# Attention block with a 4-bit feed-forward network: another order of the dequantising passes, head and token normalisations and tail

### What does this kernel compute?

```python
def _layernorm(x, axis=-1, eps=1e-05):
    m = jnp.mean(x, axis=axis, keepdims=True)
    v = jnp.var(x, axis=axis, keepdims=True)
    return (x - m) / jnp.sqrt(v + eps)

# attention: x (8, 256, 512), 32 heads of 16
q, k, v = (x @ W.T + b for each, as (b, h, l, hd))
scores = jnp.einsum('bhqd,bhkd->bhqk', q, k) / math.sqrt(hd)
att = jax.nn.softmax(jnp.where(causal, scores, -jnp.inf), axis=-1)
out = jnp.einsum('bhqk,bhkd->bhqd', att, v) @ Wo.T + bo
x = _layernorm(x + out)

# feed-forward, M = 1792; a weight is NF4_CODE[q] * absmax of its block of 64
Wg, Wu, Wd = (dequant_nf4(q, absmax) for gate, up, down)
h = jax.nn.silu(x @ Wg.T) * (x @ Wu.T)
x = _layernorm(x + h @ Wd.T)
```

### Which lines change?

- Units: tile 0 is dequantised in two quarters and a half, the last tile in three thirds (gate, up, down).
- The buffers for chain A and for the scales are rings by tile instead of by unit, so that three whole tiles are in flight even where a tile is cut.
- ScalarE's passes are interleaved: the next unit's first bends stand between the later bends of this one. Each bend has its own semaphore.
- For units 10, 13 and 16 (whole tiles 5, 8 and 11) chain B's bend is computed on VectorE, by a multiply-add ("line") and a maximum with the scaled value ("fold").
- The `FILLS` lists are new.
- The first query weights and inputs are loaded in alternating halves.
- The head normalisation is split in two functions, with one fill ahead of the last one and none inside it; a layernorm's Newton step is prepared beside the root, and of its three small steps behind the root two are left. The root of the last two layernorms is a Sqrt on ScalarE and a reciprocal on VectorE.
- The transposed tokens are copied in halves out of two banks.
- The last four tiles' down products of the second token tile are held back, and run in two column halves into banks of their own; of the first token tile only the last one is held back. The last layernorm takes its statistics by halves.

```diff
 TILE = 3 * D
 HALVED = 4
-UNITS = [(tile, n * TILE // 2, TILE // 2) for tile in range(HALVED) for n in range(2)]
-UNITS += [(tile, 0, TILE) for tile in range(HALVED, MT)]
+UNITS = [(0, 0, TILE // 4), (0, TILE // 4, TILE // 4), (0, TILE // 2, TILE // 2)]
+UNITS += [(tile, n * TILE // 2, TILE // 2) for tile in range(1, HALVED) for n in range(2)]
+UNITS += [(tile, 0, TILE) for tile in range(HALVED, MT - 1)]
+UNITS += [(MT - 1, n * D, D) for n in range(3)]
+BENT_BY_DVE = (10, 13, 16)
+BENDS = ("a", 0), ("b", 0), ("a", 1), ("a", 2), ("a", 3)
 SIDES = 3
 LOADED = 3
-HELD = 3
-HIDDEN = HELD + 2
+HELD = 1, 4
+HIDDEN = HELD[1] + 2
 
 
...
     def act_steps(self):
-        return [(u, *bend) for u in range(len(UNITS)) for bend in self.BENDS]
+
+        steps = [(0, "a", 0), (0, "b", 0)]
+        for u in range(len(UNITS)):
+            steps += [(u, "a", 1), (u + 1, "a", 0), (u, "a", 2), (u + 1, "b", 0), (u, "a", 3)]
+        return [(u, chain, n) for u, chain, n in steps
+                if u < len(UNITS) and (chain == "a" or u not in BENT_BY_DVE)]
 
     def dve_steps(self):
-        return [(u, step) for u in range(len(UNITS)) for step in ("clamp", "join", "scale")]
-
-    def bends(self, u, chain, n):
-
-        return len(self.BENDS) * u + self.BENDS.index((chain, n)) + 1
+        return [(u, step) for u in range(len(UNITS))
+                for step in (("line", "fold") if u in BENT_BY_DVE else ()) + ("clamp", "join", "scale")]
...
     def aside(self, u):
-        return self.side[:, u % SIDES, 0:UNITS[u][2]]
+        tile, start, width = UNITS[u]
+        return self.side[:, tile % SIDES, start:start + width]
+
+    def factors(self, u):
+        tile, start, width = UNITS[u]
+        return self.scales[:, tile % LOADED, start:start + width]
...
+        if tile >= LOADED:
+            sp.wait_ge(self.scaled, last_unit(tile - LOADED, start + width) + 1)
...
-            if chain == "a" and u >= SIDES:
-                act.wait_ge(self.joined, u - SIDES + 1)
+            if chain == "a" and UNITS[u][0] >= SIDES:
+                tile, start, width = UNITS[u]
+                act.wait_ge(self.joined, last_unit(tile - SIDES, start + width) + 1)
             if chain == "b":
-                act.wait_ge(self.bent, self.bends(u, "a", 0))
+                act.wait_ge(self.bent["a", 0], u + 1)
...
     def dve_step(self, dve, u, step):
         to, aside = self.place(u), self.aside(u)
-        if step == "clamp":
-            dve.wait_ge(self.bent, self.bends(u, "a", len(CHAIN_A) - 1))
+        scale, bias, slope = CHAIN_B[0]
+        folds = sum(of <= u for of in BENT_BY_DVE)
+        if step == "line":
+            dve.wait_ge(self.bent["a", 0], u + 1)
+            self.nc.vector.tensor_scalar(to, to.bitcast(I32), scale, bias, ALU.mult, ALU.add).then_inc(self.lined, 1)
+        elif step == "fold":
+            dve.wait_ge(self.lined, folds)
+            self.nc.vector.scalar_tensor_tensor(to, to, slope, to, ALU.mult, ALU.max).then_inc(self.folded, 1)
+        elif step == "clamp":
+            dve.wait_ge(self.bent["a", len(CHAIN_A) - 1], u + 1)
             self.nc.vector.tensor_scalar(aside, aside, *CLAMP, ALU.max, ALU.min).then_inc(self.clamped, 1)
         elif step == "join":
             dve.wait_ge(self.clamped, u + 1)
+            if u in BENT_BY_DVE:
+                dve.wait_ge(self.folded, folds)
+            else:
+                dve.wait_ge(self.bent["b", 0], u + 1 - folds)
             self.nc.vector.scalar_tensor_tensor(to, to, FLOOR, aside, ALU.max, ALU.add).then_inc(self.joined, 1)
         else:
             dve.wait_ge(self.joined, u + 1)
-            dve.wait_ge(self.scales_loaded[u % LOADED], 16 * (u // LOADED + 1))
-            self.nc.vector.scalar_tensor_tensor(to, to, OFFSET, self.scales[:, u % LOADED, 0:UNITS[u][2]], ALU.subtract,
-                                           ALU.mult, reverse0=True).then_inc(self.scaled, 1)
+            dve.wait_ge(self.scales_loaded[u], 16)
+            self.nc.vector.scalar_tensor_tensor(to, to, OFFSET, self.factors(u), ALU.subtract, ALU.mult,
+                                                reverse0=True).then_inc(self.scaled, 1)
...
     'act': [
-        19, 5, 5, 6, 4, 1, 2, 1, 8, 2, 1, 2, 5, 2, 3, 2, 5, 3, 5, 2, 3, 4, 0, 0,
+        22, 5, 7, 6, 5, 0, 1, 1, 7, 2, 0, 1, 4, 4, 2, 3, 7, 0, 7, 0, 3, 6, 9, 0,
     ],
     'dve': [
-        0, 0, 0, 0, 0, 1, 0, 0, 0, 1, 0, 0, 0, 0, 0, 0, 0, 0, 1, 2, 0, 0, 0, 3, 0, 0, 0, 3, 0, 0, 0, 0, 3, 0,
-        0, 0, 2, 1, 0, 1, 2, 0, 0, 0, 1, 0, 0, 2, 0, 1, 2, 0, 6, 3, 0, 1, 3, 4, 3, 0, 2, 5, 1, 0,
+        0, 0, 0, 0, 1, 1, 0, 0, 0, 2, 0, 0, 0, 0, 0, 0, 1, 0, 2, 0, 0, 0, 0, 1, 0, 0, 0, 3, 0, 0, 0, 0, 5, 0,
+        0, 1, 0, 1, 1, 1, 1, 1, 4, 0, 3, 3, 2, 4, 2, 4, 4, 0, 5, 1, 5, 2, 4, 4,
...
@@ -263,38 +290,43 @@
                 f, which = divmod(n, 2)
                 sp.dma_start(wqk[:, f, which], w_qk[f, which]).then_inc(wqk_loaded[n], 16)
 
-            load_wqk(0)
-            for half in range(2):
+            def load_first(half):
                 ks = slice(KT // 2 * half, KT // 2 * (half + 1))
+                sp.dma_start(wqk[:, 0, 0, ks], w_qk[0, 0, :, ks]).then_inc(first_loaded[half], 16)
                 sp.dma_start(x_in[:, ks], x_t[:, ks]).then_inc(x_loaded[half], 16)
+
+            load_first(0)
+            load_first(1)
             sp.dma_start(bqk[:], b_qk).then_inc(bqk_loaded, 16)
             load_wqk(1)
+            deq.load_codes(sp, 0)
...
-            for n in range(2 * QT):
+            for n in range(QT):
                 root(n)
...
                 fill()
-                act.wait_ge(xt_done, t + 1)
-                nc.scalar.activation(xt[:, :, t * P:(t + 1) * P], ps_x[t][:].rearrange("p (k n) -> p k n", k=KT),
-                                     ACT.Copy).then_inc(xt_copied, 1)
+                for half, bank in enumerate((ps_x[t], ps_o[t])):
+                    act.wait_ge(xt_done, 2 * t + half + 1)
+                    nc.scalar.activation(xt[:, 2 * half:2 * half + 2, t * P:(t + 1) * P],
+                                         bank[:, 0:2 * P].rearrange("p (k n) -> p k n", k=2),
+                                         ACT.Copy).then_inc(xt_copied, 1)
...
             fill()
+            for n in range(QT, 2 * QT):
+                act.wait_ge(moments_done, n + 1)
+                nc.scalar.activation(rs[:, 0, n:n + 1], moments[:, n, 1:2], ACT.Sqrt, bias=consts[:, 0:1],
+                                     scale=1.0).then_inc(root_done, 1)
...
-            def normalise_heads(f, cols=slice(0, L)):
-                first, n = cols.start == 0, f + (cols.start > 0)
-                fill()
-                if first:
-                    dve.wait_ge(pv_done, 2 * f + 2)
-                    if f >= 2:
-                        dve.wait_ge(at_done, f - 1)
+            def invert_sums(f, cols=slice(0, L)):
+                if f >= 2:
+                    dve.wait_ge(at_done, f - 1)
                 sums = ps_o[f % 2][:, L + cols.start:L + cols.stop]
                 nc.vector.reciprocal(inverses[:, f % 2, cols], sums).then_inc(inverted, 1)
-                fill()
+
+            def normalise_heads(f, cols=slice(0, L)):
+                n = f + (cols.start > 0)
                 dve.wait_ge(inverted, n + 1)
                 nc.vector.tensor_tensor(at_t[:, f, cols], ps_o[f % 2][:, cols], inverses[:, f % 2, cols],
                                         ALU.mult).then_inc(at_done, 1)
 
-            def measure(n):
-                dve.wait_ge(z_done, n + 1)
-                nc.vector.bn_stats(stats[:, n], y[:, n % QT]).then_inc(stats_done, 1)
-                dve.wait_ge(stats_done, n + 1)
-                nc.vector.bn_aggr(moments[:, n], stats[:, n]).then_inc(moments_done, 1)
+            def measure(n, part=0, cols=slice(0, D)):
+                nc.vector.bn_stats(stats[:, n, part], y[:, n % QT, cols]).then_inc(stats_done, 1)
+
+            def add_attention(t):
+                dve.wait_ge(bo_added, QT)
+                dve.wait_ge(o_done, t + 1)
+                nc.vector.tensor_tensor(y[:, t], ps_x[t][:], y[:, t], ALU.add).then_inc(z_done, 1)
+                dve.wait_ge(z_done, t + 1)
+                measure(t)
+                dve.wait_ge(stats_done, t + 1)
+                aggregate(t, 1)
+
+            def aggregate(n, parts):
+                nc.vector.bn_aggr(moments[:, n], stats[:, n, 0:parts]).then_inc(moments_done, 1)
+                dve.wait_ge(moments_done, n + 1)
+                nc.vector.tensor_scalar(rs[:, 2, n:n + 1], moments[:, n, 1:2], EPS, -0.5, ALU.add, ALU.mult).then_inc(newton, 1)
 
             def normalise(n):
-                variance, root, factor, inverse = (rs[:, k, n:n + 1] for k in range(4))
+                root, negative, factor, inverse = (rs[:, k, n:n + 1] for k in range(1, 5))
+                if n >= QT:
+                    dve.wait_ge(root_done, n - QT + 1)
+                    nc.vector.reciprocal(root, rs[:, 0, n:n + 1]).then_inc(rs_done, 1)
```

(153 more changed lines are left out.)

17 lines of the change are left out of this document (9 added, 8 removed).

### What did one profiled run look like?

How to read it: one execution, slowest core, us unless ns; L and a number is a source line. 1 busy time by engine, 2 the same in 40 slices (tenths; PEclk the granted TensorE clock), 3 DMA queues, 4 the chain that set the end, 5 groups by cost and what they waited for, 6 DMA issues and landing times.

```text
span 161.5 us, 2585 instructions; the slowest of 8 cores (159.0 to 161.5 us)
## 1 busy us (share of the span) xinstructions
PE 144.7 (90%) x1024; PEld 103.1 (64%) x1024; DVE 115.7 (72%) x152; ACT 121.6 (75%) x116; POOL 22.9 (14%) x44
## 2 busy tenths in 40 slices
PE   7999999999977999992899998999999999999910
PEld 7987787555554664331897874787667766778400
DVE  5446999978877997298731999729698378891462
ACT  3039998987996699998879999979999999800000
POOL 7300000430821333303300000000000000000020
PEclk9999999999999999998589999999999999999995
DMA  6799989999999997059190254640515600000011
GB/s 103 233 304 294 352 208 378 336 164 295 335 319 328 322 350 251 5 213 329 60 350 21 49 174 170 196 177 18 145 58 187 195 0 0 4 0 2 0 65 65
DMA packets 7787, 28.47 MB, mean 176 GB/s; under 512 B 992, under 2 KB 992, under 8 KB 7520
## 3 DMA queue, kind: packets, MB, share of 16 engines
q1 hardware_dynamic: 7776, 28.32, 55.6%
HBM read 27.79 MB, written 0.52 MB: 175 GB/s over the span
## 4 chain that ended last, share of the span: by engine, by line
PE 55%; DVE 26%; ACT 9%; issue 5%; POOL 2%; POOLq 0%; DVEq 0%; ACTq 0%
PE ps_s L647 23%; PE ps_o L654 11%; DVE red L399 9%; PE ps_s L573 6%; ACT side L125 4%; PE ps_s L533 4%; DVE w_a L138 3%; ACT pt L365 3%; PE ps_o L558 2%; PE ps_x L542 2%; PE ps_o L619 2%; PE ps_s L586 2%; DVE w_a L134 2%; DVE stack_q L417 1%; DVE side L131 1%
## 5 line engine op out<-in xcount | busy, mean ns | idle before, releaser
L125 ACT ACTIVATE side<-side 128x1536 f32<-128x1536 f32 (+1 forms) x54 | 64.5, 1194 | 0.8
L647 PE MATMUL ps_s<-xt,w_a 128*128 128x256 f32 (+1 forms) x144 | 27.6, 352 | 0.7 <-ACT xt L369 0.7
L647 PEld LDWEIGHTS ps_s<-xt,w_a 128*128 128x128 f32 x144 | 24.4, 209 | 5.3 <-issue 2.4
L520 DVE TENSOR_TENSOR hid<-ps_s,silu_g 128x256 f32<-128x256 f32 x14 | 5.9, 422 | 18.8 <-PE ps_s L647 11.5
L342 POOL TENSOR_SCALAR_AFFINE_SELECT pt<-pt 128x512 f32<-128x512 f32 x16 | 11.1, 718 | 46.5 <-ACT pt L365 46.5
L125 ACT ACTIVATE side<-w_a 128x768 f32<-128x768 int32 (+1 forms) x11 | 11.1, 1008 | 8.8 <-DMA w_a<-q_codes 8.6
L399 DVE TENSOR_REDUCE red<-ps_s 128x12 f32<-128x1536 f32 x8 | 14.0, 1756 | 3.8 <-PE ps_s L586 3.7
L365 ACT ACTIVATE pt<-ps_s 128x1536 f32<-128x1536 f32 x8 | 11.6, 1449 | 5.1 <-PE ps_s L573 5.1
L131 DVE TENSOR_SCALAR side<-side 128x1536 f32<-128x1536 f32 (+1 forms) x18 | 13.9, 773 | 1.5 <-ACT side L125 1.5
L647 PE MATMUL ps_s<-xt,w_c 128*128 128x256 f32 x64 | 14.5, 379 | 0.0
L647 PEld LDWEIGHTS ps_s<-xt,w_c 128*128 128x128 f32 x64 | 12.2, 190 | 3.4 <-issue 1.7
(11 more groups left out here) (77 smaller groups left out, 219.9 us busy)
## 6 DMA issues: line engine op xcount, KB each, us to landing
scales<-absmax SPq DMA_DIRECT2D x10, 768.0 KB, 4.4
w_a<-q_codes SPq DMA_DIRECT2D x8, 384.0 KB, 13.7
scales<-absmax SPq DMA_DIRECT2D x8, 384.0 KB, 13.6
w_c<-q_codes SPq DMA_DIRECT2D x4, 768.0 KB, 11.6
w_a<-q_codes SPq DMA_DIRECT2D x3, 768.0 KB, 19.8
w_d<-q_codes SPq DMA_DIRECT2D x3, 768.0 KB, 7.7
wqk<-w_qk SPq DMA_DIRECT2D x8, 256.0 KB, 7.9
wv<-w_t SPq DMA_DIRECT2D x1, 1024.0 KB, 13.4
```

Source lines behind the costliest of these rows:

```text
L125: self.nc.scalar.activation(to, of, ACT.Prelu, bias=bias, scale=scale, alpha=slope).then_inc(self.bent, 1)
L647: done = nc.tensor.matmul(gate_up_bank(j)[:, matrix, cols], slots(j)[:, start:start + P], xt[:, k, cols], start=k == 0, stop=k == KT - 1)
```

### What were the times without the change?

| | |
|---|---|
| measured, median of 3 (us) | 163.73 (163.07 to 182.83) |
| profiled execution (us) | 163.32 |
| its span on the slowest core (us) | 161.5 |
| TensorE busy in the span (us) | 144.7, 90% |
| ScalarE busy (us) | 121.6, 75% |
| VectorE busy (us) | 115.7, 72% |
| GpSimd busy (us) | 22.9, 14% |
| share of the chain that ended last: TensorE, VectorE, ScalarE | 55%, 26%, 9% |

### What was predicted before the run?

The prediction took TensorE to set the feed-forward stage's time, busy 15.00 of 15 us. Its terms, 1.0 + 1.8 + 0.6 + 2.2 = 5.6 us off 163.7, gave 158.1 us, range 155.9 to 161.4.

### Did it help?

Change in run time: -3.9%.

| | before | after |
|---|---|---|
| ratio after to before, 95% interval | | 0.9605 [0.9542, 0.9669] |
| profiled execution (us) | 163.32 | 156.64 |
| its span on the slowest core (us) | 161.5 | 154.7 |
| median core's span (us) | 160.7 | 153.95 |
| mean granted clock over the cores | 0.965 to 0.976 | 0.988 to 0.998 |

The kernel became faster by 3.95%: 0.9605 of the 163.4 us of before is 157.0 us, where 158.1 us had been predicted. The plain median of four executions (167.57 us) holds two that were disturbed; the ratio compares undisturbed ones.

What follows compares the result with a forecast made beforehand.

Steps and rivals of the forecast that it cites:

- Tokens and copy, 1.8 us: Between attention and first gate product: scaling pass 0.95 us, small step 0.2 us, halved transposes and copy 0.7 us; 1.8 us.
- The last exponentials, 1.0 us: Ahead of the seventh exponential, one ScalarE bend pass instead of two, the second of 1.49 us; 1 us off.
- The first product stays at half clock: First gate product runs at half clock, 3.78 us, and was expected to stay so; no gain counted.
- Short stalls, 0.6 us: A few short TensorE stalls between tiles were expected to go, about 0.6 us together.
- The bends on VectorE buy TensorE nothing: Feed-forward stage: three bends moved to VectorE free ScalarE, gain TensorE nothing, and fit: 11 us of VectorE work at worst.
- The tail, 2.2 us: At the end: first token tile finished about 1.6 us sooner, shorter normalisations; 2.6 us together, less 0.4 us guard.
- The feared late load of the root's table: In the tail, ScalarE's root might wait for its table; 0.4 us was held back as a guard.
- The way to slower: New pass order and VectorE work delay a tile; two 4 us half-clock stalls give 166 us; chance of slower 0.05.

Runs made afterwards that it cites:

- my first gap run: Kernel before, with 24 small bfloat16 matmuls of no use put into TensorE's 2.96 us wait for the first token tile; ratio 0.9958 [0.9908, 1.0008].

### Why was the prediction right, and where its steps were not?

The prediction was 158.1 us; the measured ratio of 0.9605 [0.9542, 0.9669] makes 157.0 us of 163.4 us. The direction, the size and the place of the main gain held. The steps did not: the sum had 1.0 us for earlier exponentials, 1.8 us for earlier tokens, 0.6 us for stalls, 2.2 us for the tail and nothing for the clock, and by the traces of the slowest cores these came to -0.3, 2.6, 1.3, 1.7 and 1.6 us. Too much by 1.8 us in two places and too little by 3.1 us in three: that the total came within 1.2 us is partly luck.

**The main cause is the handoff from attention to the feed-forward products:** four VectorE passes moved out of the head and token normalisations, and the transposes and copies of the tokens cut in halves. By the two traces 4.25 of the 6.8 us lie there: the first gate product starts 7.20 us after the last weighing is done instead of 9.81 us, and the stretch behind it is 1.64 us shorter because the product runs at 2.4 GHz (2.02 us) and no more at 1.2 GHz (3.78 us). On the median core it is 3.5 us, still the largest part. With this handoff alone on the kernel before, all eight cores took these same 7.2 and 8.3 us, with the product at the full clock. With it undone in the kernel after, the kernel took 164.8 us beside 157.6 us, though 4.5 us of that came from ScalarE's queue standing behind a late VectorE pass. The tail (1.7 us) and the stage between (1.3 us) are gains of their own and stayed in full when the handoff was undone.

**"Tokens and copy, 1.8 us": right in mechanism, too small; it measured 2.6 us.** The tokens came 1.8 us sooner behind the last weighing, where 1.15 us had been put down (one VectorE pass of 0.95 us and a small step). The missed part is GpSimd. Before, two VectorE passes ran beside its two root steps, and these took 0.41 and 1.27 us; with the passes moved ahead of the last head normalisation, and nothing else changed, they took 0.19 and 0.55 us. The Trainium skill ("SBUF — State Buffer", "SBUF: two separate sides") says that GpSimd and VectorE share one port pair as an exclusive lock, against VectorE operations with two SBUF inputs or in a two-port mode, and that the loser waits for the whole instruction. By that rule a pass beside a GpSimd step delays it, and the trace agrees: each step doubled or more. The transposes and copies in halves were put at 0.7 us. They took 0.8 us less on the slowest core, but 0.46 us of that is the clock: the four transposes took 1.12 us at 1.2 GHz there, and 0.66 us on the five cores that were still at full clock before. On those the halves brought 0.34 us.

**"The last exponentials, 1.0 us": wrong, it came to 0.3 us of loss.** The seventh exponential did start 1.5 us sooner. But the four VectorE passes that left the normalisations now filled the idle time in which GpSimd masks the last weights, and the mask went from 1.22 to 2.31 us; TensorE waited 1.46 us for it. With only the fills moved on the kernel before, the mask went to 1.77 us. With the handoff undone in the kernel after, it was back at 1.22 us and the weighing was done 0.8 us sooner on the median core, only 0.1 to 0.6 us ahead of kernels with the old front. So the step was worth less than 1 us even without the mask. The prediction took a pass out of the normalisations and did not ask what it would slow where it went.

**"The first product stays at half clock": wrong, and worth 1.6 us.** Before, TensorE idled 2.96 and 0.69 us ahead of the product with only the transposes between, and all eight cores fell to 1.2 GHz. After, it idles 1.15 and 0.35 us ahead of it (and 0.45 us behind it), and none fell. With matmuls of no use in the gap of the kernel before, all eight kept 2.4 GHz and the product took 2.05 us. I had the shorter waits in my own sum and did not ask what they do to the clock.

**"Short stalls, 0.6 us": 1.3 us.** From the first to the last down products after takes 60.33 us instead of 61.62 us. Before, TensorE waited for a hidden product (0.57 us) and for the last tile (0.21 us). After, it has no wait in this stage. By the starts of the matmuls the two waits cost 0.84 and 0.45 us, more than the idle time shown, so a sum of idle times prices such a stall too low.

**"The bends on VectorE buy TensorE nothing": nearly.** With the three bends back on ScalarE and all else as after, TensorE waited 0.43 us for a late Silu near 124 us, on all eight cores, and the stretches from the last weighing to the last VectorE instruction took 0.7 us longer. That VectorE has room for them was right: no wait appeared.

**"The tail, 2.2 us": 1.7 us.** With the tail alone on the kernel before the ratio was 0.9926 [0.9869, 0.9982]. The start of the last normalisations was misread. I took 151.61 us for the end of all six down products, but the twelve records from 148.84 us on cover 5.31 us, so only the first token tile's three were done. After has two in its place, and one product of 0.86 us is what the start gains, not 1.6 us. The series behind it shrank from 7.4 to 6.6 us, near the 6.4 us expected. The feared late load of the root's table did not come: it ran at 142.45 us, 4.7 us ahead of its first use.

**The way to slower** that I named, a late tile that lets TensorE stall and fall back to half clock, is real but not in this version. With the handoff alone and the old list of fills TensorE waited 2.1 us for a hidden product, and on one core of eight the clock fell behind that wait, which cost another 1.7 us and set the time of that execution. With the handoff undone in the new order, ScalarE's blocked queue cost 4.5 us. The new order of the passes is what keeps the handoff's gain.

**Not shown.** The first weights and inputs loaded in halves, the smaller first units and the interleaved bends were not tried by themselves. The traces show no gain of theirs up to the last weighing (67.44 us before, 67.72 us after).

### What carries over to other kernels?

Price a shorter wait of TensorE twice: the time itself, and what the clock does behind it; here 2.6 us of earlier start brought 1.6 us more. Before filling an engine's idle time, look at who works beside it: VectorE passes next to GpSimd steps made those 1.4 to 2.3 times as long, which was a gain where they were taken away and a loss where they were put. And count how many instructions a row's record holds before taking its end for the end of the work.

### What did the runs show of the hardware?

- How many cores fell to 1.2 GHz for the first product varied with TensorE's idle time before the first transposes and between them and the product. With 2.96 and 0.69 us all eight fell, with 1.63 and 0.69 us six, with 1.35 us and 1.3 to 1.6 us five. With 1.16 us and 0.52 to 0.62 us one fell (the kernel after with the bends on ScalarE), and with 1.16 and 0.35 us none, in three runs. Cores with the same idle stretches fell and did not fall, so these alone do not decide it. A single wait of 2.1 us in the feed-forward stage, the handoff alone on the kernel before, lowered the clock on one core of eight.
- The slowing between GpSimd and VectorE goes both ways: while the mask took 2.31 us, VectorE's clamp took 0.99 us and its join 1.27 us on the slowest core, against 0.53 and 0.96 us for the same shapes in the kernel before. The join was slowed on five of the eight cores, the clamp on all.
- Small bfloat16 matmuls, 128 by 128, took 0.11 us each at the start of the kernel (56 in 6.08 us) and 0.06 us each in the gap (24 in 1.50 us); my first gap run was sized by the wrong one.
